# Attention units 1 to 6 worked on by halves of the nodes

### What is the reference?

```
h = relu(layernorm(x))                              # x: [16, 512, 256], adj: [512, 512]
# GAT with 4 heads, then one output head ("out") on their concatenation:
Wh = h @ W[head]                                    # [512, 256]
e  = leaky(f1[:, None] + f2[None, :]), masked by adj # f1, f2 = Wh @ a[:O], Wh @ a[O:]
attn = softmax(e)                                   # [512, 512], over the last axis
head = elu(attn @ Wh)
# out = elu(GAT_out(heads)); y = ffn(out) + out; x = x + layernorm(y)
# h = relu(layernorm(x)); x = x + deg * (h @ Wi.T + b) + adj @ (h @ Wj.T)
```

### Which lines change?

`SPLIT` now holds all ten units. In PE's list, `transposes` and `attention` of units 1 to 6 become `half_transposes` and `half_attention` in the same places. On DVE, `maximum(n)` and `inverse(n)` over four tiles become two calls each over two tiles, at the same places. Through `SPLIT`, the helpers of the other engines change as well: the probabilities' parts and elu of these units are laid out by node half, and the first `elu_exp` waits for the first half of the attention alone. `project`, `spread`, `out_project` and all else keep their places.

```diff
-SPLIT = (0, 7, 8, 9)
+SPLIT = (0, 1, 2, 3, 4, 5, 6, 7, 8, 9)
...
             half_attention(0, 1)
-            transposes(1, 0)
+            half_transposes(1, 0)
             spread(3)
             idle_between(3)
-            transposes(1, 1)
-            attention(1, 0)
-            attention(1, 1)
+            half_transposes(1, 1)
+            half_attention(1, 0)
+            half_attention(1, 1)
             project(0, 3, 1)
-            transposes(2, 0)
+            half_transposes(2, 0)
             project_wide(0)
             out_project(0, 0)
             project_wide(1)
-            transposes(2, 1)
-            attention(2, 0)
+            half_transposes(2, 1)
+            half_attention(2, 0)
             spread(4)
             project(1, 1, 0)
-            attention(2, 1)
+            half_attention(2, 1)
...
             masked(1, 1)
-            maximum(1)
+            maximum(1, 0)
+            maximum(1, 1)
...
-            inverse(1)
+            inverse(1, 0)
+            inverse(1, 1)
             normalise_rows(1, (0, 1, 2, 3))
...
```

More of the change, by code:

```diff
@@ L828, in _ @@
             project_wide(1)
-            transposes(2, 1)
-            attention(2, 0)
+            half_transposes(2, 1)
+            half_attention(2, 0)
             spread(4)
             project(1, 1, 0)
-            attention(2, 1)
+            half_attention(2, 1)
             spread(5)
             out_project(0, 1)
-            transposes(3, 0)
+            half_transposes(3, 0)
             project(1, 1, 1)
             project(1, 2, 0)
-            transposes(3, 1)
+            half_transposes(3, 1)
             spread(6)
-            attention(3, 0)
-            attention(3, 1)
+            half_attention(3, 0)
+            half_attention(3, 1)
             project(1, 2, 1)
-            transposes(4, 0)
+            half_transposes(4, 0)
             out_project(0, 2)
             spread(7)
-            transposes(4, 1)
+            half_transposes(4, 1)
             project(1, 3, 0)
-            attention(4, 0)
-            attention(4, 1)
-            transposes(5, 0)
+            half_attention(4, 0)
+            half_attention(4, 1)
+            half_transposes(5, 0)
             out_project(0, 3)
             project(1, 3, 1)
[L854 to L857, removed]
+            half_transposes(5, 1)
+            half_attention(5, 0)
+            half_attention(5, 1)
+            half_transposes(6, 0)
             out_project(1, 0)
             spread(8)
-            transposes(6, 1)
-            attention(6, 0)
-            attention(6, 1)
+            half_transposes(6, 1)
+            half_attention(6, 0)
+            half_attention(6, 1)
             half_transposes(7, 0)
@@ L1611, in _ @@
             elu(0, 1)
-            maximum(2)
+            maximum(2, 0)
+            maximum(2, 1)
             masked(3, 0)
@@ L1615, in _ @@
             masked(3, 1)
-            maximum(3)
+            maximum(3, 0)
+            maximum(3, 1)
             prob_lo(1, 3)
-            inverse(2)
+            inverse(2, 0)
+            inverse(2, 1)
             normalise_rows(2, (0, 1, 2, 3))
@@ L1630, in _ @@
             masked(4, 1)
-            inverse(3)
+            inverse(3, 0)
+            inverse(3, 1)
             prob_lo(2, 3)
-            maximum(4)
+            maximum(4, 0)
+            maximum(4, 1)
             masked(5, 0)
@@ L1641, in _ @@
             values_lo(1, 1, 1)
-            inverse(4)
-            maximum(5)
+            inverse(4, 0)
+            inverse(4, 1)
+            maximum(5, 0)
+            maximum(5, 1)
             prob_lo(3, 2)
@@ L1647, in _ @@
             masked(6, 1)
-            inverse(5)
+            inverse(5, 0)
+            inverse(5, 1)
             values_lo(1, 2, 0)
-            maximum(6)
+            maximum(6, 0)
+            maximum(6, 1)
             values_lo(1, 2, 1)
@@ L1660, in _ @@
             masked(7, 1)
-            inverse(6)
+            inverse(6, 0)
+            inverse(6, 1)
             elu(4, 0)
```

### What does the profiler show before the change?

One profiled execution on the slowest core, in us unless ns is written; L12 is line 12 of the kernel. 1 busy time (PEld: TensorE's weight loads), 2 busy tenths in 40 slices (PEclk: granted clock), 3 DMA queues, 4 the chain that ended last, 5 costly groups with the idle time before them and its releaser, 6 DMA issues.

```text
span 190.7 us, 3792 instructions; the slowest of 8 cores (187.9 to 190.7 us)
## 1 busy us (share of the span) xinstructions
PE 180.5 (95%) x1278; PEld 166.8 (87%) x1278; DVE 144.4 (76%) x382; ACT 134.4 (70%) x284; POOL 108.5 (57%) x151
## 2 busy tenths in 40 slices
PE   3859999999999999999999999999989999999994
PEld 3739979997998899899898989999978998899894
DVE  1667789999854996679699593939985997996552
ACT  3522997989789999999799577755799456533310
POOL 4501199845086476967669579823457776646100
PEclk9997999999999999999999999999999999999999
DMA  4999100388103000070300000300000000000023
GB/s 143 150 378 329 53 0 0 85 159 189 42 3 110 0 0 2 5 192 31 110 0 0 3 0 0 110 5 0 2 0 3 0 3 0 0 0 3 24 88 110
DMA packets 5474, 11.13 MB, mean 58 GB/s; under 512 B 968, under 2 KB 2896, under 8 KB 5328
## 3 DMA queue, kind: packets, MB, share of 16 engines
q1 hardware_dynamic: 5456, 10.90, 20.6%
HBM read 9.85 MB, written 1.05 MB: 57 GB/s over the span
## 4 chain that ended last, share of the span: by engine, by line
PE 75%; DVE 6%; POOL 5%; DMA 5%; issue 3%; ACT 3%; SPq 1%; DVEq 0%; ACTq 0%; POOLq 0%
PE banks L629 12%; PE banks L693 8%; PE banks L632 6%; PE banks L601 5%; DMA p<-adj 5%; PE banks L780 4%; PE banks L762 4%; PE banks L698 4%; PE banks L658 4%; PE banks L612 3%; PE banks L440 3%; PE banks L441 3%; PE banks L442 2%; PE banks L731 2%; PE banks L784 2%
## 5 line engine op out<-in xcount | busy, mean ns | idle before, releaser
L1401 DVE TENSOR_TENSOR pT_lo<-banks,pT_hi 128x512 fp32r<-128x512 f32 x40 | 26.2, 683 | 8.2 <-ACT pT_hi L911 8.2
L989 ACT ACTIVATE p<-p,nm 128x512 f32<-128x512 f32 x40 | 28.9, 741 | 0.0
L1356 DVE CUSTOM_DVE_ANT_0 q<-mask,banks,some 128x512 f32<-128x512 bf16 x36 | 25.1, 744 | 1.0 <-PE banks L560 0.4
L911 ACT ACTIVATE pT_hi<-banks 128x512 fp32r<-128x512 f32 x40 | 22.6, 607 | 4.3 <-PE banks L612 2.3
L1797 POOL TENSOR_TENSOR h_lo<-yb,h_hi 128x512 fp32r<-128x512 f32 x14 | 18.0, 1298 | 10.3 <-ACT h_hi L911 10.3
L1792 POOL TENSOR_SCALAR yb<-yb 128x512 f32<-128x512 f32 x20 | 12.5, 628 | 14.0 <-ACT yb L1018 14.0
L1018 ACT ACTIVATE yb<-banks 128x512 f32<-128x512 f32 x20 | 11.8, 601 | 10.6 <-PE banks L664 4.7
L1407 DVE SCALAR_TENSOR_TENSOR yb<-yb,banks 128x512 f32<-128x512 f32 x20 | 13.4, 681 | 6.7 <-POOL yb L1792 6.6
L693 PE MATMUL banks<-Wo_hi,h_hi 128*128 128x256 f32 x64 | 16.5, 289 | 0.0
L1787 POOL TENSOR_SCALAR p<-p,rinv 128x512 f32<-128x512 f32 x20 | 13.7, 699 | 4.8 <-DVE rinv L1390 4.8
L693 PE MATMUL banks<-Wo_lo,h_hi 128*128 128x256 f32 x64 | 16.0, 282 | 0.0
(11 more groups left out here) (233 smaller groups left out, 628.5 us busy)
## 6 DMA issues: line engine op xcount, KB each, us to landing
p<-adj SPq DMA_DIRECT2D x2, 512.0 KB, 9.5
xb<-x SPq DMA_DIRECT2D x2, 512.0 KB, 8.8
p<-L_gnn_W_out SPq DMA_DIRECT2D x1, 1024.0 KB, 12.8
turned_heads<-W_heads_turned SPq DMA_DIRECT2D x1, 768.0 KB, 9.9
xa<-x SPq DMA_DIRECT2D x2, 256.0 KB, 3.4
y<-L_gnn_W_heads SPq DMA_DIRECT2D x2, 256.0 KB, 7.7
yb<-L_gnn_W_heads SPq DMA_DIRECT2D x2, 256.0 KB, 10.5
xa<-adj_turned SPq DMA_DIRECT2D x1, 512.0 KB, 3.9
```

Source lines behind the costliest of these rows:

```text
L911: return nc.scalar.activation(out_ap, in_ap, ACT.Copy)
L989: nc.scalar.activation(p[:, t, :], p[:, t, :], ACT.Exp, bias=nm[:, n % 2, t:t + 1], accum_out=rsum[:, t:t + 1]).then_inc(unit_exp, 1)
L1356: nc.vector.tensor_tensor_reduce(out=q[:, t, :], in0=mask[:, t, :], in1=psum("row", n)[:, :], scale=some[:, t:t + 1] if n else 1.0, scalar ...
L1401: tt(lo, bank, f32(probs(n, 0, jt)[0]), ALU.subtract).then_inc(probs_lo, 1)
```

### What were the times without the change?

| | |
|---|---|
| time, median of 3 | 192.77 us (189.91 to 193.03) |
| profiled execution | 192.52 us |
| its span, slowest core | 190.7 us (other cores 187.9 to 189.1) |
| PE busy | 180.5 us (95%) x1278 |
| DVE / ACT / POOL busy | 144.4 / 134.4 / 108.5 us |
| chain that ended last | PE 75%, DVE 6%, POOL 5%, DMA 5%, issue 3%, ACT 3% |

### What happened to the run time?

The edit cost 2.7% of the run time.

| | before | after |
|---|---|---|
| time, median | 192.09 us of 4 (189.91 to 193.03) | 198.69 us of 4 (196.28 to 209.85) |
| ratio after to before | | 1.0273, 95% interval 1.0197 to 1.0349 |
| profiled execution, its span | 192.52, 190.7 us | 196.28, 194.5 us |
| PE busy | 180.5 us x1278 | 182.5 us x1422 |
| DVE / ACT / POOL busy | 144.4 / 134.4 / 108.5 us | 147.7 / 134.8 / 109.3 us |

Two of the four runs after were disturbed (some cores at a lower clock) and count in the median but not in the ratio; the other two took 196.28 and 196.71 us. The kernel got slower by 2.7%, well above the 0.8% forecast.

What follows compares the result with a forecast made beforehand. The prediction took TensorE to bound the kernel from 44 to 133 us. It summed 192.77 + 1.6 (narrower matmuls) + 0.3 (unit 1's wait) = 194.7 us, shaded to 194.3 us, range 191.4 to 196.8.

Steps and rivals of the forecast that it cites:

- PE sets the time in units 1 to 6, without a wait: From 44 to 133 us TensorE is busy in every stretch, its matmul groups following each other with no other engine between.
- Matmuls of 256 columns cost 0.27 us a unit, 1.6 us in all: Each unit's 24 attention matmuls become 48: 5.75 us a unit instead of 5.48, all on the path for six units.
- The transposes keep their price of 0.87 us per 8: Transposes on TensorE keep their count, and 8 take 0.87 us in either form.
- the earlier halves of exponential and elu pay nothing back: First halves come sooner, but TensorE did not wait for them; no gain, except perhaps in the tail, 0.8 us idle.
- the case made for no loss, that the idle tail would close: Relieved ACT queue lets vector and ACT reach unit 9 earlier; with unit 1's wait unchanged, the end could be 191.8 us.
- The second bank costs 0.3 us, in unit 1 alone: Unit 1's half of transposes needs both banks read out, so TensorE waits for the second pT_lo: estimated 0.3 us.
- projections between the halves hide the wait: Behind most first halves stands 1 to 3 us of projections, so the wait for both banks costs nothing there.
- DVE gets 18 small operations "into its idle time": Vector gets 18 more operations of 0.15 to 0.7 us, placed in its idle time, with no term in the sum.

### Why was the prediction right on the direction and wrong on the size?

The measured outcome is a loss of 2.7% (ratio 1.0273, interval 1.0197 to 1.0349), and 4.92 us from unit 0's attention to the last matmul, 155.69 to 160.61. Its main cause is that after the halving PE waits for DVE ahead of unit 1's attention, 2.82 of the 4.92 us. By what brings it about, the loss has three parts, none of which is the whole. The third concerns nm, the last small DVE operation of unit 1's maximum. In the order in which they were taken away or put in:

| part | us | how measured |
|---|---|---|
| transposes wait for two banks and hand over two | 1.80 | after, with the banks of units 1 to 6 filled one by one: 160.61 to 158.81 |
| attention matmuls of 256 columns, not 512 | 1.53 | before, with those matmuls cut in two alone: 155.69 to 157.22 |
| nm held up behind POOL's subtraction | 1.32 | banks one by one, and POOL held back too: 158.81 to 157.49 |
| left over | 0.27 | 157.49 - 157.22 |

They add up to 4.92 because the last line is what is left. That the narrow matmuls explain the rest is seen stage by stage: from unit 1's attention on, the kernel with both causes of waiting taken away agrees within 0.02 us per stage with the kernel before whose matmuls alone are narrow. Nearly all of the 0.27 us lies ahead of that, in stages of 2.95, 2.98 and 2.16 us against 2.87, 2.91 and 2.07. The split between the first and the third part depends on the order: with two memsets (0.20 us) ahead of that maximum in the kernel before, the collision alone cost 1.52 us, and the 1.80 us of the banks were measured while the collision still made DVE late.

- **PE sets the time in units 1 to 6, without a wait: right for the kernel before.** It was also what made the added matmuls count in full. In the kernel after, PE waits in units 1, 4 and 5.
- **Matmuls of 256 columns cost 0.27 us a unit, 1.6 us in all: right.** With the narrow matmuls alone in the kernel before the loss was 1.53 us.
- **The transposes keep their price of 0.87 us per 8, and the earlier halves of exponential and elu pay nothing back: right.** The stretch from unit 7's attention to the end took 68.10 us before and 68.12 after, so the case made for no loss, that the idle tail would close, did not occur.
- **The second bank costs 0.3 us, in unit 1 alone: right in part, and far too small.** It measured 1.80 us. The forecast counted only the second transposes of unit 1, which wait for the second of two DVE subtractions that read the first ones' banks out. It overlooked the first ones, whose banks are released by two subtractions of DVE with an inverse and four normalisations between them: there PE waited 0.81 us. It also left out the other end, that both banks are handed over late in the group, so ACT idled 1.06 us and its lateness came back as the second wait, 1.25 us. And that projections between the halves hide the wait did not hold in units 4 and 5: there 3.4 and 4.4 us of other work stand between the halves in the kernel before, and yet banks taken one by one gave back 0.31 and 0.20 us.
- **DVE gets 18 small operations "into its idle time": this step failed.** Between 29 and 36 us DVE is busy for 6.93 of 7.00 us in the kernel before (core 5); the rows that the forecast used begin at 44 us, beyond this place, and it gave these operations no cost. One more pair of small operations of 0.16 us each pushed nm from 0.08 us ahead of a 1.30 us POOL subtraction to 0.07 us behind it, and nm took 1.24 us instead of 0.16. The DVE subtraction behind it that frees the bank for PE's matmul `spread(2)` came late, and PE waited 1.00 us for it where it had not waited. With POOL held back by a wait, DVE's list unchanged, the stage fell from 4.03 to 2.95 us; with two memsets in the kernel before, it rose from 2.87 to 4.03. Both directions are shown on all eight cores. The lateness brought a second one with it: a POOL operation now fell among unit 1's normalisations, of which the third took 0.84 us instead of 0.48, again in every kernel in which nm was held up and in no other. In the kernel before with the memsets the stage behind it, up to unit 1's attention, grew by 0.27 us.

The sum of the forecast was 1.6 + 0.3 = 1.9 us; the first term held, the second was 1.80 us, and the third, of 1.32 us, was put at nothing.

Not tried: POOL held back without the edit to the banks, so what the two-bank wait would cost with DVE on time is not measured by itself. Nor was the order of a group's transposes tried apart from when its banks are waited for.

### What carries over to other kernels?

When work is cut in halves, look at what a half still takes as a whole: here it took two banks at once and gave two back at once, and in a full PE list each such wait is paid in full; filling one bank after the other gave back 1.8 of 4.9 us with the same instructions. Price added vector operations from the stretch where they land, not from the engine's share, and look in the timeline at what POOL starts there: an operation with two SBUF inputs that slips a tenth of a microsecond behind a long POOL operation waits for all of it. Compare two traces by stage from landmark to landmark of the limiting engine: here the eight cores agreed to about 0.1 us in a stage while their start and the run's time varied by several microseconds.

### What did the runs show of the hardware that was not expected?

- The length of a DVE operation in the trace can be waiting: nm (128x2 or 128x4) took 0.16 us, and 1.23 to 1.27 us when a POOL subtraction of 1.3 us had begun 0.04 to 0.08 us earlier; it ended within 0.02 us of POOL's end. No wait is shown for it, DVE counts as busy. This is the contention that the Trainium skill describes on the page "SBUF — State Buffer", section "Who interferes with whom".
- It is sharp: a shift of nm by 0.15 us against POOL made a difference of 1.1 to 1.2 us in the stage and 1.3 to 1.5 us in the end, and it came out the same way on all eight cores of each kernel.
- A normalisation of one tile (TENSOR_SCALAR, 128x512) is affected too: 0.84 to 0.85 us instead of 0.48 when a POOL operation on yb had begun 0.22 to 0.30 us before it, and that POOL operation took 0.79 to 0.86 us instead of 0.62. So here both got longer, on all eight cores of five kernels.
- Counting a semaphore up by 2 instead of 1 on sn and nm went with a distance of 0.27 us from the start of sn to that of nm, where the kernel before has 0.20, and sn too started 0.06 us later against what came before it. All eight cores of both kernels with this edit show it; the cause was not looked into.
